# Attention scores computed transposed, with the row maxima taken from a leading pass

### What is the reference?

```python
# x: (4, 256, 512), ctx: (4, 1601, 512); 32 heads of 128, 4 key/value heads
h = layernorm(x)
hidden = concat([ctx, h], axis=1)                  # 1857 keys
q = (h @ Wq).reshape(4, 256, 4, 8, 128)
k = (hidden @ Wk).reshape(4, 1857, 4, 128)
v = (hidden @ Wv).reshape(4, 1857, 4, 128)
scores = einsum('bqhgd,bkhd->bhgqk', q, k) / sqrt(128)
attn = softmax(scores, axis=-1)
x = x + einsum('bhgqk,bkhd->bqhgd', attn, v).reshape(4, 256, 4096) @ Wo
x = x + quantized_swiglu_ffn(layernorm(x))         # not touched
```

### What does the change do?

- TensorE makes the scores twice. A leading pass, two groups ahead, uses the high parts of queries and keys alone, one f16 product with the queries on the partitions; VectorE takes its extreme over the keys, in two pieces in two PSUM banks each, and adds a margin. These row shifts go to DRAM and come back on all partitions.
- The main pass makes the scores with the keys on the partitions, 512 queries wide, all three products, in a ring of two PSUM banks. VectorE subtracts the shifts into SBUF, ScalarE takes the exponential and then copies it as the f16 high part, and GpSimd subtracts to get the low part.
- The f32 transposes of the probabilities are gone. In the product with the values the probabilities are now the stationary operand, 128x128, and the values move, 128 columns and in two of the three terms one column of ones more, which gives the row sum. VectorE inverts it, ScalarE scales the output with it.
- The output now leaves attention with the queries on the partitions, so `output` transposes it, four f32 transposes for each group of heads (64 groups); GpSimd's early loads of Wo inside attention are cut in half and doubled in number (5 to 10).

```diff
@@ attend @@
-HEAD = 16
-HALF = 8
-PT, TB = 6, 3
-TURNS = ((0, 1, 2), (2, 0, 2), (1, 1, 2), (1, 1, 2))
-PV_LAG, HI_LAG, LO_LAG = 3, 1, 2
+HEAD = 4
+LEAD = 2
+QRING, BRING, DRING, ERING, SRING = 4, 3, 3, 4, 2
 VSTEPS = 5
 KSTEPS, KSTEP = 4, 512
-P_SCALE = 2.0 ** 14
-BCOLS = KEYS - 1024
+HEADROOM = 64.0
+ACOLS, BCOLS = 1024, KEYS - 1024
+PARTS = ((0, 4), (4, 8), (8, 12), (12, CHUNKS))
 
 
...
+        vhi = sb("values_hi", [P, 2, CHUNKS, D + 2], F16)
+        vlo = sb("values_lo", [P, 2, CHUNKS, D], F16)
+        qx = sb("queries_pair_more", [P, QRING - 2, 2, 2 * TOK], F16)
+        mb = sb("row_shifts_all", [P, BRING, UNITS * P], F32)
+        dt = sb("scores_below", [P, DRING, 512], F32)
+        pe_ = sb("probs", [P, ERING, 512], F32)
+        pt = sb("probs_t", [P, 2, CHUNKS, 2, 512], F16)
+        ob = sb("out_rows", [P, 2, UNITS, D], F32)
+        mins = sb("piece_mins", [P, 2, 2], F32)
...
+        sa = stack.enter_context(nc.psum_tensor("lead_scores", [P, 2, 1024], F32))
+        sc = stack.enter_context(nc.psum_tensor("scores_t", [P, SRING, 512], F32))
+        oacc = stack.enter_context(nc.psum_tensor("out_acc", [P, 2, 512], F32))
...
+            def lo_part(m):
+                g, c = m // CHUNKS, m % CHUNKS
+                n = rows_of(c)
+                pool.wait_ge(hi_done, m + 1)
+                nc.gpsimd.tensor_tensor(pt[0:n, g % 2, c, LO, :], pe_[0:n, m % ERING, :], pt[0:n, g % 2, c, HI, :], ALU.subtract).then_inc(lo_done, 1)
+            def early_wo(n, half):
+                cols = slice(half * HID, (half + 1) * HID)
+                hi, lo = (sh.early_wo(n)[:, part * 2 * HID + half * HID:part * 2 * HID + (half + 1) * HID] for part in (HI, LO))
+                wait(pool, wo_lo, 2 * n + half - 1)
+                pool.dma_start(sh.raw[:, cols], wo[(2 * n + half) * D:(2 * n + half + 1) * D, :]).then_inc(wo_ld, 16)
+                pool.wait_ge(wo_ld, 16 * (2 * n + half) + 16)
+                nc.gpsimd.tensor_copy(hi, sh.raw[:, cols]).then_inc(wo_hi, 1)
+                pool.wait_ge(wo_hi, 2 * n + half + 1)
+                nc.gpsimd.tensor_tensor(lo, sh.raw[:, cols], hi.bitcast(F32), ALU.subtract).then_inc(wo_lo, 1)
...
+            def spread_shifts(g):
+                sp.wait_ge(m_done, UNITS * (g + 1))
+                sp.dma_start(r_scr[g].rearrange("u q -> q u"), mrow[:, g % 2], allow_slow_non_contiguous=True).then_inc(m_st[g % 2], 16)
+                sp.wait_ge(m_st[g % 2], 16 * (g // 2 + 1))
+                wait(sp, ev_done, CHUNKS * (g - BRING + 1))
+                sp.dma_start(mb[:, g % BRING], r_scr[g].rearrange("u q -> (u q)").partition_broadcast(P)).then_inc(mb_ld[g % BRING], 16)
...
+            def lead_scores(n, piece):
+                g, u, j = n // UNITS, n % UNITS, n // (UNITS * HEAD)
+                if piece == 0:
+                    if u == 0:
+                        pe.wait_ge(q_ld[g % QRING], 32 * (g // QRING + 1))
+                        if g % HEAD == 0:
+                            pe.wait_ge(k_hi, KSTEPS * (j + 1))
+                wait(pe, (amin_done, bmin_done)[piece], n)
+                for lo in (0, 512):
+                    cols = min(512, KCOLS - 1024 * piece - lo)
+                    last = nc.tensor.matmul(sa[:, piece, lo:lo + cols], queries(g)[:, HI, u * P:(u + 1) * P],
+                                            ks[:, j % 2, HI, 1024 * piece + lo:1024 * piece + lo + cols], start=True, stop=True)
+                last.then_inc((a_done, b_done)[piece], 1)
...
             def scores_t(m):
                 g, c = m // CHUNKS, m % CHUNKS
+                j, n = g // HEAD, rows_of(c)
+                if c == 0 and g % HEAD == 0:
+                    pe.wait_ge(k_lo, KSTEPS * (j + 1))
+                wait(pe, ev_done, m - SRING + 1)
+                for k, (a, b) in enumerate(PAIRS):
+                    last = nc.tensor.matmul(sc[0:n, m % SRING, :], ks[:, j % 2, a, c * P:c * P + n], queries(g)[:, b, :], start=k == 0, stop=k == 2)
+                last.then_inc(st_done, 1)
...
+            def products(n, part):
+                g, u, j = n // UNITS, n % UNITS, n // (UNITS * HEAD)
+                first, end = PARTS[part]
+                if part == 0:
+                    if u == 0 and g % HEAD == 0:
+                        pe.wait_ge(v_lo, VSTEPS * (j + 1))
+                    wait(pe, o_taken, n - 1)
+                pe.wait_ge(lo_done, CHUNKS * g + end)
+                for c in range(first, end):
+                    r = rows_of(c)
+                    for term, (p, rhs, cols) in enumerate(((HI, vhi, D + 1), (HI, vlo, D), (LO, vhi, D + 1))):
+                        last = nc.tensor.matmul(oacc[:, n % 2, 0:cols], pt[0:r, g % 2, c, p, u * P:(u + 1) * P], rhs[0:r, j % 2, c, 0:cols],
+                                                start=c == 0 and term == 0, stop=c == CHUNKS - 1 and term == 2)
+                if part == 3:
+                    last.then_inc(pv_done, 1)
 
...
             def slot(i, u):
+                ahead, behind = lead(i, u), product(i, u)
+                for k in range(4):
+                    m = chunk(i, u, k)
+                    if m is not None:
+                        scores_t(m)
+                    if behind is not None:
+                        products(behind, k)
+                    if k < 2 and ahead is not None:
+                        lead_scores(ahead, k)
...
+            def exp(m):
+                b, n = m // (CHUNKS * HEAD * KVH), rows_of(m % CHUNKS)
+                act.wait_ge(ev_done, m + 1)
+                wait(act, lo_done, m - ERING + 1)
+                nc.scalar.activation(pe_[0:n, m % ERING, :], dt[0:n, m % DRING, :], ACT.Exp, scale=sh.score_scale[0:n, B + b:B + b + 1]).then_inc(e_done, 1)
+            def hi_part(m):
+                g, c = m // CHUNKS, m % CHUNKS
+                n = rows_of(c)
+                act.wait_ge(e_done, m + 1)
+                if c == 0:
+                    wait(act, pv_done, UNITS * (g - 1))
+                nc.scalar.activation(pt[0:n, g % 2, c, HI, :], pe_[0:n, m % ERING, :], ACT.Copy).then_inc(hi_done, 1)
...
+                nc.scalar.activation(ob[:, g % 2, u, :], oacc[:, n % 2, 0:D], ACT.Copy, scale=rk[:, n % 4:n % 4 + 1]).then_inc(o_taken, 1)
...
+            def least(n, piece):
+                dve.wait_ge((a_done, b_done)[piece], n + 1)
+                nc.vector.tensor_reduce(mins[:, n % 2, piece:piece + 1], sa[:, piece, 0:(ACOLS, BCOLS)[piece]], AX.X, ALU.min).then_inc((amin_done, bmin_done)[piece], 1)
...
+                nc.vector.scalar_tensor_tensor(out=mrow[:, g % 2, u:u + 1], in0=mins[:, n % 2, 0:1], scalar=mins[:, n % 2, 1:2], in1=lift[:, b:b + 1],
+                                               op0=ALU.min, op1=ALU.add).then_inc(m_done, 1)
...
+            def shifted(m):
+                g, c = m // CHUNKS, m % CHUNKS
+                n = rows_of(c)
+                if c == 0:
+                    dve.wait_ge(mb_ld[g % BRING], 16 * (g // BRING + 1))
+                dve.wait_ge(st_done, m + 1)
+                wait(dve, e_done, m - DRING + 1)
+                nc.vector.tensor_tensor(dt[0:n, m % DRING, :], sc[0:n, m % SRING, :], mb[0:n, g % BRING, :], ALU.subtract).then_inc(ev_done, 1)
...
+                nc.vector.reciprocal(rk[:, n % 4:n % 4 + 1], oacc[:, n % 2, D:D + 1]).then_inc(rk_done, 1)
...
@@ output @@
+            def transpose_heads(b, r):
+                pe.wait_ge(o_ld[r % 2], 128 * b + 16 * (r // 2 + 1))
+                wait(pe, o_lo, PIECES * b + (r - 1))
+                for u in range(UNITS):
+                    last = nc.tensor.transpose(ot[:, r % 2, u * P:(u + 1) * P], oraw[:, r % 2, u * P:(u + 1) * P], ident32[:])
+                last.then_inc(ot_done, 1)
...
```

More of the change, by code:

```diff
@@ L92, in first_load @@
     else:
-        eng.dma_start(sh.q16[:, 0], q_scr[0, 0:2].rearrange("a p n -> p a n")).then_inc(sh.q_ld[0], 16)
+        for part in (HI, LO):
+            eng.dma_start(sh.q16[:, 0, part].rearrange("p (a n) -> p a n", a=2),
+                          q_scr[0, 0:2, :, part * TOK:(part + 1) * TOK].rearrange("a p n -> p a n")).then_inc(sh.q_ld[0], 16)
 def project(nc, sem, sh, x, ctx_t, wq, wk, wv, k_scr, v_scr, q_scr, m_scr, w_scr):
@@ L720, in attend @@
-        r_ld = [sem(f"row_factor_loaded{p}") for p in range(2)]
-        a_taken, b_taken, o_added = sem("block_a_taken"), sem("block_b_taken"), sem("blocks_added")
+        a_done, b_done, amin_done, bmin_done = (sem(s) for s in ("lead_a_done", "lead_b_done", "min_a_done", "min_b_done"))
+        m_done = sem("row_shift_done")
+        m_st = [sem(f"row_shift_stored{p}") for p in range(2)]
+        mb_ld = [sem(f"row_shift_loaded{p}") for p in range(BRING)]
+        st_done, ev_done, e_done, hi_done, lo_done = (sem(s) for s in ("scores_t_done", "scores_shifted", "exp_done", "chunk_hi", "chunk_lo"))
@@ L727, in wait, with queries, chunk, lead @@
                 eng.wait_ge(s, value)
[L729 to L735, removed]
+        def queries(g):
```

(177 more changed lines are left out.)

315 lines of the change are left out of this document (56 added, 259 removed).

### Where does the old version spend its time?

One profiled execution on the slowest core, in us unless ns is written; L12 is line 12 of the kernel. 1 busy time (PEld: TensorE's weight loads), 2 busy tenths in 40 slices (PEclk: granted clock), 3 DMA queues, 4 the chain that ended last, 5 costly groups with the idle time before them and its releaser, 6 DMA issues.

```text
span 2466.5 us, 37743 instructions
## 1 busy us (share of the span) xinstructions
PE 2386.2 (97%) x13136; PEld 1710.3 (69%) x13136; DVE 1885.9 (76%) x3052; ACT 1441.6 (58%) x2618; POOL 271.4 (11%) x633
## 2 busy tenths in 40 slices
PE   8999999979999999999999999999999999988995
PEld 6888878856666666666666666666666666667774
DVE  4444433348898988888888888888888888866776
ACT  4333223346776766767777677777777777654331
POOL 1000001100101101011011010110100101012000
PEclk9999999989999999999999999999999999999997
DMA  7454345432212122121221212212122111117331
GB/s 243 157 179 145 126 114 168 145 108 66 87 39 74 57 70 75 48 79 48 66 70 48 70 47 67 70 48 70 44 70 70 48 55 42 41 63 225 94 94 35
DMA packets 162754, 213.89 MB, mean 87 GB/s; under 512 B 20836, under 2 KB 117252, under 8 KB 162596
## 3 DMA queue, kind: packets, MB, share of 16 engines
q1 hardware_dynamic: 152068, 174.48, 22.6%
q0 software_dynamic: 10528, 37.37, 4.9%
HBM read 145.46 MB, written 66.35 MB: 86 GB/s over the span
## 4 chain that ended last, share of the span: by engine, by line
PE 88%; DVE 5%; DMA 4%; ACT 2%; issue 2%; POOL 0%; SPq 0%; POOLq 0%; DVEq 0%; ACTq 0%
PE out_acc L899 24%; PE projected L44 19%; PE probs_t_psum L861 16%; PE scores_a L877 13%; PE scores_b L877 10%; PE attn_acc L1607 4%; DMA raw_area<-heads_scratch 2%; DVE block_mins L1045 1%; DVE keys_pair L1101 1%; PE gate_up_psum L1581 1%; DMA keys_scratch<-kv_slots 0%; DVE o_split L1546 0%; DMA raw_context<-in_ctx 0%; PE down_psum L1594 0%; ACT probs L942 0%
## 5 line engine op out<-in xcount | busy, mean ns | idle before, releaser
L861 PE MATMUL probs_t_psum<-ident,probs 128*128 128x128 f32 (+1 forms) x3840 | 1017.2, 273 | 7.1 <-DVE probs_t L1067 7.0
L899 PE MATMUL out_acc<-probs_t,values_pair 128*128 128x512 f16 (+1 forms) x2880 | 887.5, 379 | 2.0 <-DVE out_rows_b L1095 1.5
L962 ACT ACTIVATE probs_t<-probs_t_psum 128x512 f16<-128x512 f32 (+1 forms) x960 | 556.8, 594 | 344.2 <-PE probs_t_psum L861 344.2
L1067 DVE SCALAR_TENSOR_TENSOR probs_t<-probs_t_psum,probs_t 128x512 f16<-128x512 f32 (+1 forms) x960 | 634.3, 683 | 91.8 <-ACT probs_t L962 89.3
L861 PEld LDWEIGHTS probs_t_psum<-ident,probs 128*128 128x128 f32 (+1 forms) x3840 | 538.9, 141 | 109.9 <-DVE probs_t L1067 17.1
L877 PE MATMUL scores_a<-keys_pair,queries_pair 128*128 128x512 f16 x1536 | 467.3, 382 | 18.7 <-ACT probs L942 10.5
L899 PEld LDWEIGHTS out_acc<-probs_t,values_pair 128*128 128x128 f16 (+1 forms) x2880 | 282.4, 98 | 212.8 <-issue 2.4
L877 PE MATMUL scores_b<-keys_pair,queries_pair 128*128 128x512 f16 (+1 forms) x1536 | 397.6, 341 | 0.3 <-ACT probs L952 0.3
L942 ACT ACTIVATE probs<-scores_a,row_shifts,score_scales 128x1024 f32<-128x1024 f32 x256 | 308.2, 1204 | 134.9 <-DVE row_shifts L1049 133.3
L1045 DVE TENSOR_REDUCE block_mins<-scores_a 128x1 f32<-128x1024 f32 x256 | 312.7, 1221 | 61.5 <-PE scores_a L877 61.4
L952 ACT ACTIVATE probs<-scores_b,row_shifts,score_scales 128x833 f32<-128x833 f32 x256 | 267.9, 1046 | 6.7 <-DVE row_shifts L1059 6.5
(11 more groups left out here) (178 smaller groups left out, 2229.2 us busy)
## 6 DMA issues: line engine op xcount, KB each, us to landing
row_factors<-row_factor_scratch SPq DMA_DIRECT2D x64, 512.0 KB, 4.0
queries_scratch<-q_rows SPq DMA_DIRECT2D x32, 512.0 KB, 2.9
queries_pair<-queries_scratch SPq DMA_DIRECT2D x64, 256.0 KB, 2.7
heads_scratch<-out_rows SPq DMA_DIRECT2D x64, 256.0 KB, 4.2
raw_area<-heads_scratch SPq DMA_DIRECT2D x64, 256.0 KB, 2.7
fresh_area<-keys_scratch SPq DMA_DIRECT2D x16, 929.0 KB, 5.1
values_scratch<-kv_slots SPq DMA_DIRECT2D x56, 256.0 KB
fresh_area<-values_scratch SPq DMA_DIRECT2D x16, 896.0 KB
```

The lines of the kernel that those rows point to most:

```text
L861: ins = nc.tensor.transpose(tb[0:n, m % TB, u * P:(u + 1) * P], pf[:, UNITS * (g % 2) + u, c * P:c * P + n], ident[:])
L899: last = nc.tensor.matmul(oacc[:], vs[0:n, j % 2, a, c, :], pt[0:n, m % PT, b, :], start=c in (0, HALF) and k == 0, stop=c in (HALF - 1, C ...
L962: nc.scalar.activation(pt[0:n, m % PT, HI, :], tb[0:n, m % TB, :], ACT.Copy, scale=P_SCALE).then_inc(hi_done, 1)
L1067: nc.vector.scalar_tensor_tensor(out=pt[0:n, m % PT, LO, :], in0=tb[0:n, m % TB, :], scalar=P_SCALE, in1=pt[0:n, m % PT, HI, :], op0=ALU.m ...
```

### What were the times without the change?

| | |
|---|---|
| median of 3 runs | 2471.29 us (2470.02 to 2473.72) |
| the profiled execution, its own time | 2468.05 us |
| its span in the trace | 2466.5 us |
| mean granted TensorE clock | 0.988 of full speed |
| busy: TensorE / VectorE / ScalarE / GpSimd | 2386.2 / 1885.9 / 1441.6 / 271.4 us |
| stretch 560 to 2240 us, inside attention for nearly all its length: TensorE / VectorE / ScalarE / GpSimd | 1663.15 / 1472.31 / 1183.35 / 198.34 us |
| chain that ended last, TensorE's share | 88% |

### What was expected?

TensorE bounds attention: 25.7 us per group falls to 23.2, 24 expected with waits, about 105 us saved; less about 10, 15 and 30 us of new costs, net about 50 us less: 2420 us, range 2350 to 2530.

### What happened to the run time?

Change in run time: -3.5%.

| | before | after |
|---|---|---|
| median | 2471.85 us (4 runs) | 2384.51 us (4 runs, 2382.19 to 2386.56) |
| ratio, 95% interval | | 0.9649 (0.9635 to 0.9664) |
| span of the profiled execution | 2466.5 us | 2383.0 us |
| keys, values, queries | 533.8 us | 530.8 us |
| attention (first leading or score matmul to last product) | 1675.2 us | 1561.3 us |

The kernel is 3.5% faster. Attention gave back 114 us, and the output stage, which now transposes the heads, took 33 us of it. The granted clock of the output stage is 0.93 before and after, so the 33 us are not the clock's.

The account below looks back on a forecast made before the run.

Parts of the forecast that it names:

- The sum of TensorE's work per group: Attention: TensorE's matmuls and transposes take 25.7 us per group before and 23.2 us after, 160 us less in all.
- The new term: Product with the values in attention: 180 matmuls of 128 or 129 columns at 0.057 us each, 10.3 us per group.
- the allowance for the engines waiting on each other: Attention: with rings of two to four buffers a group takes 24 us, not 23.2, so about 105 us saved.
- The costs against it: Leading and last slots (some 10 us new), Wo loads (about 15 us), output stage (about 30 us); net about 50 us less.
- The output stage: After attention: 256 new transposes at 0.11 us, with longer waits for loads, cost about 30 us.
- GpSimd's stops for Wo: Attention: GpSimd waits for its Wo loads in ten groups, about 15 us.
- Start and end of attention: Two leading slots and a last one take about 28 us, some 10 of them new over the tail of before.
- The strongest way to the other side: Attention: GpSimd or VectorE, slowed by each other, bounds at 26.5 us per group, about 2570 us; slower overall given 0.22.
- VectorE near 22 us per group: Attention: eight reductions and fifteen PSUM subtractions take 19 us, near 22 with small operations and key and value parts.

### Why was the prediction right, and where a size was off?

**What set the outcome.** Attention was paced by TensorE (after the change in three groups of four), and TensorE's work in a group of two heads fell from 25.7 to 23.1 us. The sixty f32 transposes of the probabilities (6.6 us) went; a leading pass over the scores (3.1 us) came, and scores and products grew by 0.3 and 0.6 us. The groups followed: 25.7 us before, 23.4 us in the mean of forty after. With sixty such transposes per group put back as extra work the kernel took 2751.6 us, 371 us more by the ratios to the kernel before, and a group took 29.7 us, so each costs about 0.1 us beside all other work. Together that is more than the whole gain.

**The sum of TensorE's work per group** was right. Forecast were 25.7 us before and 23.2 after (its terms add up to 23.1); measured are 25.7, and 23.0 to 23.1 in the groups that TensorE fills. The new term, 180 products of 128 or 129 columns each with its own weights, was taken from eight transposes of that size in a row at 0.057 us, and twelve products in a row ran at 0.057 us. The Trainium skill, "TensorE: Matmul & The Clock Gate", "Back-to-back issue gap", gives about 56 ns as the gap of an isolated 128-column matmul and about 81 ns for a sustained stream of pairs of weight load and matmul. This trace differs from the second figure: its sustained stream of such pairs runs at 57 ns. By 81 ns the products would take 14.6 us, an estimate from that page, and with the other terms as they are the change would have lost.

**The step that was mis-sized** is the allowance for the engines waiting on each other: "with rings of two to four buffers I expect 24 us per group". It added 0.8 us to TensorE's work, from no row; the steady groups needed 0.3. The groups therefore gave back 64 x 2.3 = 147 us where the forecast put 105 (its own 1.7 x 64 is 109). The time came out 35 us below the 2420 us forecast, inside the range.

**The costs against it** were right in kind and 12 us too small. The output stage grew by 33 us where the forecast had 30. With its transposes left out the kernel took 2347.1 us and that stage 262 us in place of 291. GpSimd's stops for Wo cost about 23 us in ten groups; the kernel before already lost about 8 us in the five groups with its own loads (27.4 us in place of 25.9), so 15 us are new, as forecast. With the load issued one unit ahead the kernel took 2366.5 us. Start and end of attention, forecast at 10 us more than before, come to about 19 us more; this is what the lengths of attention leave when groups and loads are taken off. At the start TensorE waited 11.2 us for the queries of the third group and 9.4 us for VectorE's reductions. Keys, values and queries took 3 us less, with nothing changed there. Together: 147 - 33 - 15 - 19 + 3 = 83 us, the difference of the two profiled executions.

**The strongest way to the other side**, GpSimd and VectorE slowing each other until they set the pace at 26.5 us, was half real. (Its 2570 us lay outside the forecast's own range, which ended at 2530.) VectorE's operation on one column took 933 ns in the mean in place of about 200, since 200 of its 256 runs ended only when an operation of GpSimd did; written with scalar operands it took 261 ns and the kernel 2360.0 us. GpSimd itself was hardly slowed. VectorE stood at 447 of 460 us, just under TensorE's 457, and in one group of four it, not TensorE, set the pace: that group takes 23.9 us in place of 23.0 or 23.1, because four low parts of values fall into it. With 3.4 us of TensorE's work per group left out (one of three product terms) that group still took 23.9 us and the kernel only came to 2336.8 us, with VectorE busy 456 of 460 us; with the cheaper row shift as well it came to 2271.9 us, 107 us less where the two gains alone add up to 65. So the change stayed clear of the other limit by less than a microsecond per group. The forecast had VectorE near 22 us per group with its small operations cheap; measured are 22.4 us, of which the held row shifts are 4 x 0.93.

### What carries over to other kernels?

Sum TensorE's work per step from the pace of starts, not from listed durations. Swapping which operand stands still can remove transposes altogether, and short matmuls with their own weights ran at column pace here (128 columns in 0.057 us, 512 in 0.216). When such a change brings another engine to within a few per cent of the bound, the next gain needs both relieved at once. Look at the groups one by one: a mean of 23.4 us hid that one group of four had another limit. An idle engine that takes over work should not also wait on its own transfers.

### What did the runs show of the hardware that was not expected?

- A VectorE operation with two SBUF tensor operands that fell beside GpSimd's tensor_tensor (1163 ns) was held until that ended, whatever its own size: a 128x1 scalar_tensor_tensor took 199 ns at least, 933 in the mean and 1611 at most, and 200 of 256 ended within 0.04 us behind an operation of GpSimd. The same arithmetic with one tensor and two scalar operands took 261 ns. The subtraction with one operand in PSUM stayed at 676 ns. The Trainium skill, "SBUF — State Buffer", "Who interferes with whom", says that a VectorE instruction with two SBUF inputs contends with a GpSimd instruction that reads SBUF; by that rule, the traces agree.
- With that held operation taken away the others of its kind took longer: the low part of the values 693 ns before that edit and 1088 ns after, that of the keys 741 and 1098.
- GpSimd's part hardly slowed in return: over 960 instructions 1144 ns at the least, 1163 in the mean and 1467 at the most.
